# Fourteen upper copies placed anew, two upper pieces stored from SBUF, and the upper sums moved to ScalarE

### What is the reference?

```python
causal_mask = jnp.tril(jnp.ones((H, W), dtype=bool))          # H = W = 2048, 16 channels
xm = jnp.where(causal_mask, x, 0)
y = conv_general_dilated(xm, weight[:, None], padding=((5, 0), (5, 5)), feature_group_count=16)   # 6 x 11 taps
conv = jnp.where(causal_mask, y, 0)

x = x + conv(group_norm(x), L0_conv_weight)     # groups of 2 channels, over both whole images
x = x + conv(group_norm(x), L1_conv_weight)
```

### Which lines change?

- ScalarE now sums all upper pieces 0 to 13 (before: 12 of them), and the two passes (sum, and sum of squares) of a piece are separate entries of its order. VectorE keeps piece 15 and a share of piece 14, which falls from 3 blocks of 512 words to 2.
- Pieces 11 and 15 are no longer copied from DRAM to DRAM but stored from the SBUF buffers that they were loaded into, on SP's queue behind the first-stage loads. GpSimd and ScalarE wait for these stores (`s_kept`) before they overwrite the buffers.
- The other 14 copies have new places. Before: 2 after the first root, one after every third squared early chunk (9), one at each of the first 5 steps of the last stage. After: 1 after the root, 5 after squares 7, 14, 23, 25 and 26 (counted from 0), 8 at steps 0 to 4, 7, 10 and 13.
- The mask product matmuls go one by one into parts 18 and 19 (before: several at a time into part 20); the totals' matmul goes from part 31 to part 32.
- The sums of layer 0's weights and the load of the first mask are issued a little later, and the order strings are new.

```diff
@@ -48,10 +48,13 @@
 NUP = CPG * UP_PIECES
 NBIG = 5
 UP_LAST = 2
-UPS_SUMMED = (0, 1, 2, 3, 4, 5, 6, 7, 8, 9, 10, 13)
+UPS_SUMMED = tuple(range(14))
 UP_SHARED = 14
+UPS_HELD = (11, 15)
+UPS_COPIED = [n for n in range(NUP) if n not in UPS_HELD]
+COPIES_AT_SQUARES, COPIES_AT_STEPS = (7, 14, 23, 25, 26), (0, 1, 2, 3, 4, 7, 10, 13)
 UP_HALF = 2 * BNS
-UP_SHARE = 3 * BNS
+UP_SHARE = 2 * BNS
 
 
 
...
@@ -101,10 +104,10 @@
 
 
 
-LOADS = "xxxxxxxxxxxxyxuxxyxuxuxuxyuxuxuxyuxuxuxyxxuuuuuu"
-COUNTS = "xxxxxxoxoxoxxoxxooyoxoxxoyoxoxoxoxoyoxoxooxoyoxmoxooxoyoxoxououoshaob"
-ACT_READS = "ooooooooUoooUoUoUooUoUooUooUoUooUooooUooUoUo"
-POOL_READS = "ddddddddddddmdmmdmdmmmdmmdmmdmmmdmmdmdmdmdmdmdmdmd"
+LOADS = "xxxxxxxxxxxyxxuxyxuxxuyxuxuyxxuuxyxuxuuxuxuuxuuu"
+COUNTS = "xxxxxxoxoxoxxoxooyoxxoxoyoxxoxoyoxoxoyoxoxooxmoyoxoxoooxoxoooxsoohab"
+ACT_READS = "ooooooooUUooUoUoUUooUUoUUoooUUoUUoooUUoUoUoUUoUoUoUUoUUoUoUUUo"
+POOL_READS = "ddddddddddddmdmmdmdmmmdmmdmmdmmmdmmdmdmdmdmdmdmdmdm"
 
 
 def decode(letters, **items):
...
@@ -131,15 +134,15 @@
 
 
 FIRST_PARTS = ACT_READS.count("o")
-HOOK_PART, HOOK_AFTER = 31, 3
-MASKS_PART, MASKS_AT = 20, 1
+HOOK_PART, HOOK_AFTER = 32, 4
+MASKS_PART, MASKS_LAST = 18, 19
 
 COUNTED = [item for item in FIRST[:-UP_LAST] if item[0] == LOW or item[1] not in UPS_SUMMED]
 ALL_PARTS = [("out", n) for n in range(NEP)]
 DVE_FIRST = decode(COUNTS, x=EARLY_ITEMS, y=LATE_ITEMS, u=[(UP, n) for n in range(NUP - UP_LAST) if n not in UPS_SUMMED],
                    o=ALL_PARTS, m=[("masks", 0)],
                    s=[("totals", 0)], h=[("shared", 0)], a=[("last", 0)], b=[("tail", 0)])
-ACT_FIRST = decode(ACT_READS, o=ALL_PARTS, U=[(UP, n) for n in (*UPS_SUMMED, UP_SHARED)])
+ACT_FIRST = decode(ACT_READS, o=ALL_PARTS, U=[(UP, (n, power)) for n in (*UPS_SUMMED, UP_SHARED) for power in range(2)])
 POOL_FIRST = decode(POOL_READS, d=[("differ", k) for k in range(NE)], m=[("mask", k) for k in range(NE)])
 ORDER_COUNTED = [i for i in DVE_FIRST if i[0] in (LOW, UP)]
 assert sorted(map(str, ORDER_COUNTED)) == sorted(map(str, COUNTED))
...
@@ -316,10 +317,9 @@
 
 
 PLAN0 = """
-    rWrsppfppprpfhgfwffpgfrxglhgplyrppgpufrpvhpplpgrpffopppAggfffgigoBhifkffkcYgpoggfipzlgffpppkhfggfolpgiZfkfodgggpffipkggfgogfiggfogkik
+    rWhrsrpwphppfglfrlgpxpppuryvfhplrfgfgfpzpffApBYpoghpfgigpofpfkgfigkcffgopgfpggiflpgZkgppgffphofflikgfogggifppdpfpkfofgggikpgfoggifgk
     """.replace(" ", "").replace("\n", "")
 
-UPPERS_FIRST, UPPERS_EACH = 2, 3
 
 
 def order0():
...
@@ -695,6 +696,13 @@
                     load_up(which)
             sp.dma_start(c16[:, MASK16:], cst16[:, MASK16:]).then_inc(s_centre, 16)
 
+            for n in UPS_HELD:
+                ch, k = divmod(n, UP_PIECES)
+                sp.wait_ge(s_up[n % NBIG], 16 * (n // NBIG + 1))
+                if n == NUP - 1:
+                    sp.wait_ge(s_up_tail, 16)
+                sp.dma_start(out_u[ch][k], big[n % NBIG][:, 0:UP_WORDS]).then_inc(s_kept, 16)
+
             def load_xs(k):
                 ch, q = EARLY[k]
                 if XS_AFTER[k] >= 0:
...
@@ -770,6 +779,7 @@
                     if q == 0:
                         pool.wait_ge(s_bn, NBN)
                         pool.wait_ge(s_up_sum, 2 * len(UPS_SUMMED))
+                        pool.wait_ge(s_kept, 16 * len(UPS_HELD))
                     else:
                         pool.wait_ge(s_lo, k)
                     G.memset(pads(ch, q), 0.0).then_inc(s_pad, 1)
...
@@ -846,17 +856,17 @@
                 act.wait_ge(s_edge, EDGES_UPTO[k])
                 A.activation(y_part(ch, q, t0, t1)[:, 1], part_ps(n)[0].rearrange("p t k -> p (t k)"), ACT.Identity).then_inc(s_raw_a, 1)
 
-            def sum_up(n):
+            def sum_up(item):
+                n, power = item
                 m, at = (len(UPS_SUMMED), UP_SHARE) if n == UP_SHARED else (UPS_SUMMED.index(n), 0)
                 act.wait_ge(s_up[n % NBIG], 16 * (n // NBIG + 1))
-                if m == 0:
+                if m + power == 0:
                     act.wait_ge(s_ps_zero, 1)
                     act.wait_ge(s_shift, 1)
-                for k, func in enumerate((ACT.Identity, ACT.Square)):
-                    if k + m:
-                        act.wait_ge(s_up_sum, 2 * m + k)
-                    A.activation(junk[:, at:UP_WORDS], big[n % NBIG][:, at:UP_WORDS], func, bias=NEG_SHIFT,
-                                 accum_out=acc_up[:, k, m:m + 1]).then_inc(s_up_sum, 1)
+                else:
+                    act.wait_ge(s_up_sum, 2 * m + power)
+                A.activation(junk[:, at:UP_WORDS], big[n % NBIG][:, at:UP_WORDS], (ACT.Identity, ACT.Square)[power], bias=NEG_SHIFT,
+                             accum_out=acc_up[:, power, m:m + 1]).then_inc(s_up_sum, 1)
 
             for what, which in ACT_FIRST:
                 (early_out if what == "out" else sum_up)(which)
...
@@ -869,12 +879,11 @@
             n_upper = [0]
 
             def copy_upper():
-                ch, k = divmod(n_upper[0], UP_PIECES)
+                ch, k = divmod(UPS_COPIED[n_upper[0]], UP_PIECES)
                 act.dma_start(out_u[ch][k], xu[ch][k]).then_inc(s_upper, 16)
                 n_upper[0] += 1
 
-            for _ in range(UPPERS_FIRST):
-                copy_upper()
+            copy_upper()
 
             def weights_hi(layer, ch, di):
                 src = wcentre[:, ch] if di == 0 else bands[:, layer, ch, 1]
...
@@ -897,6 +906,7 @@
                     act.wait_ge(s_scales, 1)
                     if q == 0:
                         act.wait_ge(s_bn, NBN)
+                        act.wait_ge(s_kept, 16 * len(UPS_HELD))
                     else:
                         act.wait_ge(s_lo, k)
                     A.activation(parts(ch, q)[0][:, :, PAD:], x_of(ch, q)[:, :, PAD:], ACT.Identity, scale=XS2).then_inc(s_hi, 1)
...
@@ -932,7 +942,7 @@
                     act.wait_ge(s_mixed, k + 1)
                     squares(raw_of(ch, q), SZ, BZ[ch], sums_slot(ch, q + 1), TPC).then_inc(s_junk, 1)
                     n_junk[0] += 1
-                    if k % UPPERS_EACH == UPPERS_EACH - 1:
+                    if k in COPIES_AT_SQUARES:
                         copy_upper()
                 elif letter == "r":
                     early_out(FIRST_PARTS + k)
...
@@ -957,7 +967,7 @@
                 A.activation(out, src, ACT.Identity, scale=KS1[ch], bias=OB[ch]).then_inc(s_out_a, 1)
                 if q >= F[ch] and t0 > 0:
                     continue
-                if n_upper[0] < NUP:
+                if s in COPIES_AT_STEPS:
                     copy_upper()
                 for k in splits_after(s):
                     act.wait_ge(s_diff, k + 1)
...
@@ -1051,11 +1054,8 @@
                     if low_at == LOW_PIECES:
                         dve.wait_ge(s_bn, BN_UPTO[LOW, which])
                         V.bn_aggr(AG_LOW, bn[:, 0:6 * LOW_PIECES]).then_inc(s_low_total, 1)
-                elif what == UP:
-                    dve.wait_ge(s_up[which % NBIG], 16 * (which // NBIG + 1))
-                    up_at = count(big[which % NBIG], UP_WORDS, up_at)
                 elif what == "totals":
-                    assert low_at == LOW_PIECES and up_at == up2_at
+                    assert low_at == LOW_PIECES
                     first_totals()
                 elif what == "shared":
                     dve.wait_ge(s_up[UP_SHARED % NBIG], 16 * (UP_SHARED // NBIG + 1))
...
@@ -1420,14 +1422,14 @@
                 if n == MASKS_PART:
                     pe.wait_ge(s_cst, 16)
                     pe.wait_ge(s_bands1, 16)
-                    terms = list(mask_conv())
-                per = -(-len(terms) // (len(matmuls) - MASKS_AT))
+                if n >= MASKS_PART:
+                    terms = mask_terms[:len(matmuls)]
+                    del mask_terms[:len(matmuls)]
                 for j, matmul in enumerate(matmuls):
-                    if j >= MASKS_AT:
-                        for term in terms[(j - MASKS_AT) * per:(j - MASKS_AT + 1) * per]:
-                            ins = term()
-                            if term is terms[-1]:
-                                ins.then_inc(s_mmc, 1)
+                    if j < len(terms):
+                        ins = terms[j]()
+                        if n == MASKS_LAST and j == len(terms) - 1:
+                            ins.then_inc(s_mmc, 1)
                     if n == HOOK_PART and j == HOOK_AFTER:
                         pe.wait_ge(s_ones, 1)
                         pe.wait_ge(s_sums0, 1)
...
```

More of the change, by code:

```diff
@@ L158 @@
 UP_PER = len(pieces_of(UP_WORDS))
-NUP1 = NUP - UP_LAST - len(UPS_SUMMED)
-UP1_PIECES = NUP1 * UP_PER
 assert UP_SHARED == NUP - UP_LAST == NUP - 2
 UP2_PIECES = UP_PER + len(pieces_of(UP_SHARE))
-NBN = LOW_PIECES + UP1_PIECES + UP2_PIECES
+NBN = LOW_PIECES + UP2_PIECES
 X_ZEROS = LOW_COUNT * P - N_LOWER
@@ L248 @@
 UNITS.insert(HOOK_PART + 1, ("stats0",))
-UNITS.insert(MASKS_PART + 1, ("masks",))
+UNITS.insert(MASKS_PART, ("masks",))
```

(47 more changed lines are left out.)

### Where does the old version spend its time?

One profiled execution on the slowest core, in us unless ns is written; L12 is line 12 of the kernel. 1 busy time (PEld: TensorE's weight loads), 2 busy tenths in 40 slices (PEclk: granted clock), 3 DMA queues, 4 the chain that ended last, 5 costly groups with the idle time before them and its releaser, 6 DMA issues.

```text
span 394.4 us, 6408 instructions; the slowest of 8 cores (389.1 to 394.4 us)
## 1 busy us (share of the span) xinstructions
PE 360.7 (91%) x2267; PEld 241.7 (61%) x2267; DVE 284.1 (72%) x527; ACT 212.0 (54%) x288; POOL 145.0 (37%) x328
## 2 busy tenths in 40 slices
PE   8999999999998999938986918999997999999995
PEld 3997656888776666513443414555564677875694
DVE  3668465546799799926984254969779999997872
ACT  1114857747256167746789264177565455555542
POOL 1766687634665553940300000210401323232223
PEclk9999999969999899986999776999999999999999
DMA  7999999999961969998999732099983343333433
GB/s 166 318 322 329 328 331 333 331 323 333 338 215 39 252 127 215 214 258 218 243 284 272 162 126 106 2 238 247 249 213 136 139 168 145 147 131 136 167 135 109
DMA packets 16960, 84.24 MB, mean 214 GB/s; under 512 B 2208, under 2 KB 4896, under 8 KB 16160
## 3 DMA queue, kind: packets, MB, share of 16 engines
q1 hardware_dynamic: 16416, 67.06, 54.4%
q10 hardware_dynamic: 512, 16.77, 18.3%
HBM read 66.00 MB, written 34.59 MB: 255 GB/s over the span
## 4 chain that ended last, share of the span: by engine, by line
PE 61%; DVE 18%; DMA 14%; ACT 4%; issue 2%; POOL 0%; POOLq 0%; ACTq 0%; DVEq 0%
PE psum L1435 31%; PE psum L1499 22%; DMA big<-xs 14%; DVE store L1287 4%; PE psum L1520 3%; DVE bn L1013 3%; ACT store L966 2%; DVE store L1221 2%; PE psum L1369 2%; DVE big L1289 1%; DVE store L1265 1%; PE psum L1543 1%; DVE store L1166 1%; PE psum L1428 1%; PE psum L1367 1%
## 5 line engine op out<-in xcount | busy, mean ns | idle before, releaser
L1499 PE MATMUL psum<-store,wparts 128*128 128x448 f16 (+39 forms) x795 | 85.6, 256 | 3.4 <-DVE big L1282 3.3
L1499 PEld LDWEIGHTS psum<-store,wparts 128*128 128x128 f16 x795 | 58.1, 97 | 24.2 <-issue 4.3
L1319 PE MATMUL psum<-store,wparts 128*128 128x472 f16 (+10 forms) x264 | 54.5, 360 | 12.7 <-DVE edge_parts L1192 7.7
L847 ACT ACTIVATE store<-psum 128x320 f32<-128x320 f32 (+10 forms) x38 | 16.8, 442 | 75.7 <-PE psum L1435 74.5
L1021 DVE TENSOR_TENSOR store<-psum,store 128x640 f32<-128x640 f32 (+10 forms) x38 | 31.9, 839 | 33.0 <-ACT store L847 32.8
L1221 DVE SCALAR_TENSOR_TENSOR store<-store,sc,big 128x128 f32<-128x128 f32 (+13 forms) x27 | 31.6, 1191 | 30.6 <-DMA big<-xs 30.4
L1435 PE MATMUL psum<-store,bands 128*128 128x320 f32 (+36 forms) x174 | 50.5, 418 | 0.0
L1435 PE MATMUL psum<-store,edge_parts 128*128 128x320 f32 (+36 forms) x174 | 49.9, 413 | 0.3 <-PE psum L1369 0.3
L858 ACT ACTIVATE junk<-big,sc 128x2047 bf16<-128x2047 f32 (+1 forms) x26 | 49.5, 1902 | 0.4
L1319 PEld LDWEIGHTS psum<-store,wparts 128*128 128x128 f16 x264 | 26.7, 102 | 37.3 <-issue 19.9
L1013 DVE BATCH_NORM_STATS2 bn<-store 128x6 f32<-128x512 f32 (+4 forms) x88 | 44.7, 565 | 2.6 <-DMA store<-xl 2.4
(11 more groups left out here) (230 smaller groups left out, 541.2 us busy)
## 6 DMA issues: line engine op xcount, KB each, us to landing
out_u<-xu ACTq DMA_DIRECT2D x16, 1023.5 KB, 12.6
big<-xu SPq DMA_DIRECT2D x15, 1023.5 KB, 26.5
store<-xl SPq DMA_DIRECT2D x2, 1032.0 KB, 17.9
store<-xl SPq DMA_DIRECT2D x2, 968.0 KB, 27.9
store<-xl SPq DMA_DIRECT2D x2, 904.0 KB, 30.4
out_l<-big SPq DMA_DIRECT2D x2, 896.0 KB, 6.9
store<-xl SPq DMA_DIRECT2D x2, 840.0 KB, 28.3
big<-xs SPq DMA_DIRECT2D x2, 832.0 KB, 16.4
```

The costliest lines, as they stand in the source:

```text
L1319: ins = T.matmul(out[:, t:t + cnt, o:o + width], wt, src[:, :, p0:p0 + width], start=b not in seen, stop=last_of[b] == n)
L1499: ins = T.matmul(out[r][:, t:t + cnt, k0:], wt, src[:, :, k0:], start=r not in started, stop=last_of[r] == j)
```

### How long did it take before?

| what | before |
|---|---|
| time, median of 3 runs | 395.82 us (395.35 to 396.71) |
| the profiled execution's own time | 396.3 us |
| its span, slowest core (core 2) | 394.4 us |
| spans of all cores | 389.1 to 394.4 us |
| mean granted TensorE clock, core 2 | 0.950 of full |
| PE, DVE, ACT, POOL busy | 360.7, 284.1, 212.0, 145.0 us |
| moved by DMA | 84.24 MB |

### What was expected?

The prediction took late loads of shifted inputs, sharing DMA engines with the copies, to bound the second stage. From 395.8 us it took off 12 us, half of TensorE's 23 us idle time there, giving 384 us, range 376 to 394.

### Faster or slower?

Change in run time: -3.1%.

| | before | after |
|---|---|---|
| time, median | 395.76 us (4 runs, 395.35 to 396.71) | 383.48 us (4 runs, 381.96 to 385.64) |
| ratio, 95% interval | | 0.969 (0.964 to 0.974) |
| spans of the cores in the profiled execution | 389.1 to 394.4 us | 370.6 to 383.8 us |

The change makes the kernel 3.1% faster, 12.3 us. The slowest core is core 4 after (core 2 before). First the page of the kernel after: a DMA queue (packets, MB, share of 16 engines), then groups of instructions (busy us, mean ns | idle before them, and what ended it).

What follows compares the result with a forecast made beforehand.

Steps and rivals of the forecast that it cites:

- the second stage waits for the shifted loads: Second stage: the chain stands four times at loads of shifted inputs, 56 us in all; VectorE idles 30.4 us for them.
- the copies slow the loads by the time they take on the DMA engines: Second stage: DRAM to DRAM copies share DMA engines with shifted loads; about 6.5 copies, 29 us of DMA time, leave.
- I take half, 12 us: Second stage, 160 to 250 us: of TensorE's 23 us idle, half returns as gain; some step passing between engines stays.
- Earlier statistics only start the shifted loads some 4 us sooner: First stage: moving sums from VectorE to ScalarE brings little, as TensorE is busy 58.40 of 60 us up to 160 us.
- the copies moved into the last stage are free there: Last stage: the three copies that move into it find DMA engines that are mostly idle.
- the two stores from SBUF are harmless: Near 112 to 125 us: the two stores from SBUF fall where the loads for the statistics are over.
- The way to the other side that was named: Totals' matmul about 3 us later and SBUF stores delay the second stage, TensorE's order sets its end: 399 us; slower 0.10.

### Why the prediction came out right, and where steps in it missed

The kernel got 12.3 us faster, 395.76 to 383.48 us, where 384 us was forecast. The main cause is the one named: most of the DRAM to DRAM copies of the output above the diagonal no longer compete with the loads of shifted inputs. Put back to their old places in the changed kernel, they take it to 404.3 us (1.75% slower than before, so about 7 us); their new places alone, in the kernel before, take it to 375.0 us (5.7% faster); and with 11 of them cut to a sixteenth of their bytes, all else untouched, the kernel before takes 367.9 us. As shares of the time before, the places are worth 4.9% in the changed kernel and 5.7% in the kernel before, 19 to 23 us, and the rest of the change gives 7 to 10 us of it back. The number came out right by luck, as two errors cancelled: the places were put at 12 us, about half of what they are worth, and costs of 7 to 10 us elsewhere in the change had no term in the sum.

- **That the second stage waits for the shifted loads** held. VectorE's wait for them is 31.9 us before and 6.8 us after (median of the cores), and it is back at 35.2 us with the old places in the changed kernel. With the new places it is 6.8 to 10.2 us, whatever the orders and sums.
- **That the copies slow the loads by the time they take on the DMA engines** held. On core 4, from 160 to 225 us, these engines were busy 0.97 of the time before, 0.75 with the places alone and 0.56 with the small copies. The prediction put 4.5 us of DMA time to each copy and 29 us to the 6.5 copies that leave the stretch; moving them gained 23.1 us. It is not one for one: the small copies took 48 us of DMA time away (18.3% of 394.4 us before, 6.5% of 366.1 us then) and gained 29 us, since TensorE is then nearly full. Whether a copy and a load hinder each other in the engines or in the memory behind them, no run separates. The Trainium skill, page "DMA: Bandwidth & Descriptors", section "Issuing engines are not separate DMA queues", says that DMAs issued by the scalar, sync or gpsimd engine run on the same 16 DMA engines and interleave. The traces agree: the copies are issued on ScalarE's queue, the loads on SP's, and still VectorE's wait for the loads falls from 31.9 to 3.4 us (median of the cores) when the bytes of the copies go.
- **"I take half, 12 us"** is the first step that failed. The reason given was that some of TensorE's idle time is the passing on of a step between engines and stays. Less of it stayed than half: on core 4, from 160 to 250 us, TensorE is idle 90 - 64.2 = 25.8 us before, 90 - 81.5 = 8.5 us with the places alone and 90 - 86.1 = 3.9 us with the small copies (in the last two the last stage begins at about 230 and 225 us, and TensorE is busy without a gap from there to 250 us, so the idle time left is all of the second stage). Most of what looked like passing on ended, then, at the same late loads. The term was 23.1 us, not 12. Part of it comes back through the clock: the granted clock in this stretch of core 4, as a mean share of its full level (2.4 GHz), is 0.85 before, when TensorE was busy 64 of 90 us, and 0.96 with the places alone, when it was busy 82 us. Over the whole span of core 4 the same 2267 matmuls are busy 352.2 us before and 349.1 us with the places alone, while the span falls by 20.5 us (389.1 to 368.6): about 3 us come as shorter matmuls, 17 us as idle time that is gone.
- **"Earlier statistics only start the shifted loads some 4 us sooner"** is the second. They start 5.8 us later (122.5 to 128.3 us). The prediction counted what VectorE is spared and not what ScalarE gets. ScalarE also takes the middle third of each early part out of PSUM, and VectorE waits for that before it can take out the rest. With the added passes ScalarE is nearly full in the stretch before the totals (on core 0, from 100 to 115 us, busy 13.2 of 15 us, before 6.5), and VectorE's spared time turns into waiting. These are groups of core 0 from 98 to 131 us, before and then after (busy us, mean ns | idle before them, what ended it):

```profile
L1021 DVE TENSOR_TENSOR store<-psum,store 128x704 f32<-128x704 f32 (+1 forms) x8 | 7.3, 907 | 1.3 <-ACT store L847 1.3
```

```profile
L1026 DVE TENSOR_TENSOR store<-psum,store 128x704 f32<-128x704 f32 (+1 forms) x8 | 7.3, 924 | 11.4 <-ACT store L857 11.3
```

- The same in the timeline of core 4 after: an output of PSUM on ScalarE (L857) comes right behind two passes of 2 us each, without a gap.

```profile
110.61 2.00 ACT L868 ACTIVATE junk<-big,sc 128x2047 bf16<-128x2047 f32 x1
112.50 0.19 ACT L868 ACTIVATION_READ_ACCUMULATOR junk<-big,sc 128x1 f32 x1
112.78 2.00 ACT L868 ACTIVATE junk<-big,sc 128x2047 bf16<-128x2047 f32 x1
114.69 0.19 ACT L868 ACTIVATION_READ_ACCUMULATOR junk<-big,sc 128x1 f32 x1
114.78 0.47 ACT L857 ACTIVATE store<-psum 128x384 f32<-128x384 f32 x1
```

- The waiting is not all of the delay. On core 0 after, VectorE aggregates the statistics of the lower triangle (L1056, 2.5 us) at 117.9 us, before at 106.1 us, and behind it an operation on 128x1 elements takes 1.94 us, though such operations take 0.16 us elsewhere; it ends together with an operation of GpSimd (the section on the hardware has both). TensorE waits 2.8 us for VectorE there. What ends last before the shifted loads start at 128.8 us are VectorE's last statistics (128.7 us), not ScalarE's last sum (126.9 us).
- The new first stage as a whole (sums, its orders, the mask products, the totals' matmul one part later) costs 1.3 to 1.5%, 5 to 6 us, measured with either order of the second stage. No run took the sums alone. The traces show the wait for ScalarE and the slow operations beside GpSimd in it, and do not split the 5 to 6 us between them.
- **The new order of the second stage** had no term in the sum. With the old first stage it costs 4.8 us (380.4 for 375.6 us). In that run the first mixing of a chunk starts 4 us later though the totals come as early, behind four early parts where it stood behind two, and the last one 9 us later. Which of its swaps costs the time was not tried.
- **That the copies moved into the last stage are free there** held: with ten copies in it the last stage takes 139.1 us from its first output to the end, with five, before, 138.8 us. That the two stores from SBUF are harmless held with the old order of the second stage (375.6 for 375.0 us); they bring nothing either, as the two copies that they replace leave only the last stage. But they are not over by 125 us, as the prediction had it: after, the second is issued at about 118 us and takes some 15 us, beside the shifted loads. With the old first stage and the new order ScalarE waits 1.1 to 4.0 us for it on six of eight cores; in the kernel after nothing does, as its totals come later.
- The way to the other side that was named, a later second stage, is what happened in part. It cost 7 to 10 us, against the 19 to 23 us that the places gave, since the loads and not TensorE's order had set that stage's end.

### What carries over to other kernels?

Ask of every background copy which loads it shares the DMA engines with, and put it where nothing waits for a load: here that alone was worth 5.7%, with no byte less. When a stretch is bound by late loads, count most of the idle time of the engine that would then bound it as gain (here 17 of 26 us with fewer copies in the stretch, 22 with hardly any), unless a wait in the trace can be shown to have another origin. When work moves from one engine to another to relieve it, look at what else the receiving engine hands on in that stretch, and, where a change has several parts, price each with a sign: the best kernel here was a part of the change, not the whole.

### What did the runs show of the hardware?

Operations of VectorE on 128x1 elements, which take 0.16 us elsewhere, sometimes took 1.4 to 2.0 us, and then they ended together with a tensor_tensor of GpSimd that ran beside them. Core 4 after, VectorE and then GpSimd (start us, us, engine, line, operation):

```profile
129.58 1.40 DVE L1073 TENSOR_TENSOR sc<-sc 128x1 f32<-128x1 f32 x1
131.01 0.16 DVE L1074 SCALAR_TENSOR_TENSOR sc<-sc 128x1 f32<-128x1 f32 x1
...
131.88 1.72 DVE L1079 SCALAR_TENSOR_TENSOR sc<-sc 128x1 f32<-128x1 f32 x1
```

```profile
129.20 1.77 POOL L747 TENSOR_TENSOR edges<-store 128x896 f32<-128x896 f32 x1 [3.74 <-PE psum L1437]
...
131.51 2.08 POOL L752 TENSOR_TENSOR store<-store 128x896 f32<-128x896 f32 x1
```

L1073 ends at 130.98 us and L747 at 130.97 us; L1079 at 133.60 us and L752 at 133.59 us. The two together add 1.24 + 1.56 = 2.8 us ahead of the totals, on cores 2 and 4 but not on the other six, where GpSimd's operation started after L1079; core 4 is the slowest core after. Another such operation, L1036, is slow on all cores but core 2. Core 0 after, VectorE and then GpSimd; both end at about 123.05 us:

```profile
121.12 1.94 DVE L1036 SCALAR_TENSOR_TENSOR sc<-sc 128x1 f32<-128x1 f32 x1
```

```profile
121.10 1.95 POOL L752 TENSOR_TENSOR store<-store 128x832 f32<-128x832 f32 x1
```

So the totals of every core wait at least 1.8 us for such operations after. It goes with the new first stage: from 112 to 137 us each core of the three kernels that have it shows two or three operations on 128x1 elements of over 1.3 us, and no core of the five kernels with the old one shows any of over 0.6 us. The Trainium skill, page "SBUF — State Buffer", section "SBUF: two separate sides", says that a VectorE operation with two SBUF inputs and a GpSimd operation that reads SBUF exclude each other for a whole instruction; the traces agree for the pairs shown. So a few microseconds of GpSimd can stand in a chain of tiny scalar operations, and how many differs from core to core.

The DMA time of one copy did not fall with fewer loads beside it: over the eight cores it is 4.5 to 4.8 us before and 3.7 to 4.9 us after, with a median of 4.6 us in both.
